# Linear attention's feed-forward: low halves of the hidden units on VectorE instead of GpSimd

**Profile.** The page is one execution under the profiler, slowest core; times in us unless marked ns, Lnnn a source line. Parts: engine busy times, 40 slices in busy tenths (PEclk is TensorE's granted clock), DMA queues, the critical chain, the costliest instruction groups (busy, mean ns, idle before and its releaser), DMA issues. The chain is left out here.

```text
span 2554.4 us, 44878 instructions
## 1 busy us (share of the span) xinstructions
PE 2424.0 (95%) x15716; PEld 2123.1 (83%) x15716; DVE 1908.1 (75%) x4702; ACT 1285.9 (50%) x2871; POOL 341.0 (13%) x331
## 2 busy tenths in 40 slices
PE   7999999999999999999999899987999999789997
PEld 5999999999999999999998788874777667668887
DVE  6777777777777777777777777876677776469997
ACT  3555555555555555555555333334555555245553
POOL 6600000000000000000220233331222222120000
PEclk9999999999999999999999999996999999899999
DMA  5312112112111121121210111121001110121111
GB/s 177 132 55 70 52 48 77 52 47 76 54 73 50 50 77 49 50 77 51 100 66 25 36 54 34 46 62 65 29 32 40 44 32 20 48 72 36 54 38 46
DMA packets 83577, 146.78 MB, mean 57 GB/s; under 512 B 6456, under 2 KB 60136, under 8 KB 83312
## 3 DMA queue, kind: packets, MB, share of 16 engines
q1 hardware_dynamic: 79920, 133.44, 14.7%
q0 software_dynamic: 3520, 11.54, 1.4%
HBM read 61.02 MB, written 16.83 MB: 30 GB/s over the span
## 5 line engine op out<-in xcount | busy, mean ns | idle before, releaser
L781 ACT ACTIVATE att_probs<-att_probs,att_neg_top 128x128 f32<-128x128 f32 (+3 forms) x512 | 283.3, 555 | 265.8 <-DVE att_neg_top L840 262.8
L840 DVE CUSTOM_DVE_ANT_0 att_probs<-att_work,keep_causal 128x128 f32<-128x128 f32 (+3 forms) x512 | 227.5, 487 | 73.5 <-PE att_work L67 62.6
L72 DVE TENSOR_TENSOR att_probs_tl<-att_work,att_probs_th 128x384 fp32r<-128x384 f32 (+1 forms) x384 | 206.0, 591 | 4.4 <-ACT att_probs_th L793 4.4
L65 PE MATMUL attf_proj<-moef_first_hTh,attf_staged 128*128 128x512 f32 x512 | 200.8, 392 | 3.9 <-DVE att_vl L72 2.6
L67 PE MATMUL attf_proj<-moef_first_hTh,attf_staged 128*128 128x512 f32 x512 | 202.4, 395 | 0.0
L66 PE MATMUL attf_proj<-moef_first_hTl,attf_staged 128*128 128x512 f32 x512 | 202.0, 395 | 0.0
L761 ACT ACTIVATE att_qkTh<-attf_proj 128x512 fp32r<-128x512 f32 x256 | 148.8, 587 | 88.4 <-PE attf_proj L67 88.4
L793 ACT ACTIVATE att_probs_th<-att_work 128x384 fp32r<-128x384 f32 (+1 forms) x384 | 174.1, 532 | 23.7 <-PE att_work L669 23.4
L72 DVE TENSOR_TENSOR att_qkTl<-attf_proj,att_qkTh 128x512 fp32r<-128x512 f32 x256 | 164.9, 682 | 19.1 <-ACT att_qkTh L761 19.1
L669 PE MATMUL att_work<-keep_ident,att_probs 128*128 128x128 f32 x1280 | 164.3, 276 | 9.9 <-DVE att_probs L848 9.8
L848 DVE TENSOR_SCALAR att_probs<-att_probs,att_inv_total 128x128 f32<-128x128 f32 (+3 forms) x512 | 170.0, 396 | 4.5
(11 more groups left out here) (541 smaller groups left out, 7206.9 us busy)
## 6 DMA issues: line engine op xcount, KB each, us to landing
attf_staged<-moef_arena SPq DMA_DIRECT2D x128, 512.0 KB, 2.9
attf_x_in<-in_x_dram SPq DMA_DIRECT2D x8, 512.0 KB, 5.5
attf_raw<-in_wqk_dram POOLq DMA_DIRECT2D x16, 256.0 KB, 3.2
attf_x_res<-in_x_dram SPq DMA_DIRECT2D x8, 512.0 KB, 5.0
x<-attf_raw SPq DMA_DIRECT2D x8, 512.0 KB, 3.2
moe_residual<-x SPq DMA_DIRECT2D x8, 512.0 KB, 4.3
x<-moey_rows SPq DMA_DIRECT2D x8, 512.0 KB, 3.2
spf_residual<-x SPq DMA_DIRECT2D x8, 512.0 KB, 4.6
```

The costliest lines, as they stand in the source:

```text
L65: nc.tensor.matmul(out, still[0], moving[0], start=start, stop=False, **kw)
L72: return nc.vector.tensor_tensor(out, whole, high.bitcast(F32), ALU.subtract)
L781: nc.scalar.activation(row, row, ACT.Exp, bias=neg_top[:, i:i + 1], scale=-1.0, accum_out=total[:, i:i + 1]).then_inc(exp_done.sem, 1)
L840: nc.vector.tensor_tensor_reduce(out=probs[:, off[i]:off[i + 1]], in0=work[:, bank, col:col + n], in1=keep["causal"][:, S - n:S], scale=-s ...
```

**Old kernel.**

| what | value |
|---|---|
| profiled execution | 2556.1 us, span 2554.4 us |
| busy in the whole span: TensorE, VectorE, ScalarE, GpSimd | 2424.0, 1908.1, 1285.9, 341.0 us |
| busy in 1890 to 1950 us, a stretch of 60 us in the stage: TensorE, VectorE, ScalarE, GpSimd | 55.79, 45.89, 32.22, 15.98 us |
| granted clock of TensorE in that stretch | 1.00 of full speed |
| `act_low` on GpSimd, 48 in all (24 on each lane) | 1.29 us each (medians of both lanes) |
| GpSimd idle before them, until ScalarE's high half | 193.8 us on one lane, 162.9 us on the other |
| TensorE idle before `down`, until `act_low` | 7.7 us in all, after 2195 us |
| VectorE's square root steps on 128x4 between the units (L140, L141) | 0.16 us as a rule, up to 1.16 us |

**Reference program.**

```python
h = rmsnorm(x, norm1_w)
x = x + _gla(h, wq, wk, wv, gk_w1, gk_w2, gk_b, wg, gnorm_w, wo)
h2 = rmsnorm(x, ffn_norm_w)
ffn = jax.nn.silu(h2 @ w_gate) * (h2 @ w_up) @ w_down
return x + ffn
```

**Change tried.** The low half of a hidden unit is computed by VectorE, by the same helper that makes its other low halves. That of unit c - 1 stands ahead of the product (`hidden`) of unit c, and that of unit 5 behind the low halves of the next batch's input (`low_half`); in the step in which no batch is coming it stands behind the low half of the attention's output (`out_low`), and in the last step behind the product of unit 5. GpSimd keeps the scaling and shifting of rows and the scaling of the gate.

```diff
@@ GpSimd
-            def act_low(ln, i, c):
-                pool.wait_ge(ln.fh_done.sem, ln.fh_done.after(i, c + 1))
-                src = ln.t1[:].rearrange("p t d -> p (t d)")[:, (c % 2) * 512:(c % 2 + 1) * 512]
-                nc.gpsimd.tensor_tensor(ln.act[1][:, c % 2, :], src, ln.act[0][:, c % 2, :].bitcast(F32), ALU.subtract).then_inc(ln.fl_done.sem, 1)
-
             for now, back, coming, later in steps():
-                if back:
-                    act_low(*back, 0)
                 if coming:
                     scale_rows(*coming)
-                if back:
-                    act_low(*back, 1)
-                if coming:
                     shift_rows(*coming)
-                if back:
-                    act_low(*back, 2)
                 if now:
                     scale_gate(*now)
-                if back:
-                    for c in range(3, ki):
-                        act_low(*back, c)
@@ VectorE
+            def act_low(ln, i, c):
+                dve.wait_ge(ln.fh_done.sem, ln.fh_done.after(i, c + 1))
+                at = slice((c % 2) * 512, (c % 2 + 1) * 512)
+                low(nc, ln.act[1][:, c % 2, :], ln.t1[:].rearrange("p t d -> p (t d)")[:, at], ln.act[0][:, c % 2, :]).then_inc(ln.fl_done.sem, 1)
+
             def hidden(ln, i, c):
+                if c:
+                    act_low(ln, i, c - 1)
                 dve.wait_ge(ln.sg_done.sem, ln.sg_done.after(i, c + 1))
@@
                 if coming:
                     low_half(*coming, 1)
+                if back and coming:
+                    act_low(*back, 5)
                 if back and not now:
                     hidden(*back, 5)
+                    act_low(*back, 5)
@@
                 if now:
                     out_low(*now)
                 if back and now and not coming:
+                    act_low(*back, 5)
                     sum_up(*back)
```

**Forecast.** TensorE was taken to set the pace, without slack behind late low halves. Six steady steps losing 12 us and the step with no batch coming 3.5 us summed to 15.5 us: 2572 us predicted, range 2561 to 2580.

**Outcome.** The kernel after takes 2570.42 us (median of 4 runs, 2568.91 to 2575.89) against 2557.24 us before (4 runs), 13.2 us slower. The profiled execution has a span of 2567.0 us where the one before had 2554.4.

What follows compares the result with a forecast made beforehand.

Steps and rivals of the forecast that it cites:

- not VectorE's load: Steady step: TensorE, busy 93%, sets the pace; VectorE has a quarter of its time free, so low-half readiness counts.
- Unit 3's low half, behind the state updates: Steady step: ready at about 1951.8 while TensorE wants it at 1951.05, costing about 0.75 us.
- Unit 5's low half, behind the coming input's: Steady step: ready at about 1961.1, TensorE at its product at 1960.0, both plus the slip; about 1.2 us more.
- Each of six steady steps loses about 2 us: 12 us: Six steady steps: two late low halves make TensorE, without slack, lose about 2 us each, 12 us together.
- The step with no batch coming: Unit 4's low half waits for row scaling; down products of units 4 and 5 delay later TensorE work: about 3.5 us.
- The last step gains and loses about as much: Last step of the stage: gains and losses were to be about equal, adding nothing to the forecast.
- The way to 2553 us: Strongest way to the other side: VectorE runs far enough ahead for both low halves to come in time; about 2553 us.
- the returned stalls: VectorE's state updates, without GpSimd subtracting: 4.00 us to about 3.1, about 0.95 us per stall, three in a step.

**Why the prediction was right.**

The main cause: in VectorE's program order a few low halves of hidden units stand behind other work, and come after the moment at which TensorE wants them; TensorE, which has no slack there, waits: for low halves 18.8 us in all, where it waited 3.3 us before. Moving only those low halves forward, with all 48 subtractions still on VectorE, brought the kernel from 2570.42 back to 2556.86 us, a ratio of 0.9995 (0.9986 to 1.0005) to the kernel before the change. A steady step below is one of the six in which the attention of one batch, the feed-forward of the one before and the input of the next are all worked on; lengths of steps are those at the full granted clock.

- **What counts is when each low half is ready, "not VectorE's load".** Right. VectorE is busy for 46.2 us of a steady step after the change and 44.4 us before; the kernel with the low halves moved forward has the same 46.3 us in a step of 58.3 us, which is even less than the 58.47 us before the change.
- **Unit 3's low half, behind the state updates, was to cost 0.75 us a step.** It costs 0.6 us: with it put between the second and the third update the step fell from 60.14 to 59.54 us. TensorE's wait for it was 0.55 to 0.58 us. The updates did fall from 4.00 to 3.08 us, as foreseen; at 4.00 us the low half would have come 0.92 us later.
- **Unit 5's low half, behind the coming input's, was to cost 1.2 us a step.** It costs 1.23 us: put ahead of them, the step fell from 60.14 to 58.91 us, and the kernel to 2563.34 us. TensorE's wait for it was 0.96 us; the other 0.3 us are in its busy time (54.41 and 54.11 us). The mechanism is right and the closeness in part luck: the moment at which TensorE would want the low half was set half way between two products 3 us apart, and the prediction's own times, 1961.1 and 1960.0 us, differ by 1.1 us and not by 1.2.
- **"Each of six steady steps loses about 2 us: 12 us."** A step lost 1.68 us, and the six together came out 10.6 us longer (361.6 against 351.0 us; two of them stood at a granted clock of 0.97, before only one). The two costs add to 1.83 us; the kernel with every low half moved forward shows that the rest of the change gives some 0.17 us a step back (58.3 against 58.47 us), which the sum had left out.
- **The step with no batch coming was to lose 3.5 us.** It lost 3.58 us (45.29 against 41.71 us). As foreseen, the low halves of units 4 and 5 stand there behind the attention's gating and behind its output's low half, and TensorE waits 4.08 and 2.97 us for them; with the two moved forward TensorE's waits in this stretch were 4.0 us shorter in all, and the stretch fell from 45.29 to 39.68 us. Before, TensorE waited there 2.07 us for the scaled rows, 1.15 us for a low half and 0.89 us for the state updates; the first and the last wait are gone after the change. So the waits grew by 2.9 us, and the other 0.6 us are TensorE's busy time (30.55 against 29.91 us). The prediction gave 3.5 us without a working: that it came so close is in part luck.
- **"The last step gains and loses about as much" failed.** The step lost 1.5 us: from its first hidden product to the sum of its feed-forward and the attention's output it takes 28.23 us after the change and 26.76 us before. There VectorE computes the next stage's row statistics between the products of units 0 and 1, unit 0's low half now stands behind them, and TensorE waits 1.69 us for it. The gain that was set against this did not reach the end: TensorE no longer waits 0.60 us for unit 4's low half, and 1.01 instead of 1.57 us for unit 5's, but in both kernels the sum starts only when VectorE is through with low halves of the next stage's weights, and these now stand behind unit 5's low half. No run moved a low half in this step, so this reading of its 1.5 us is argued from the timelines and not shown.
- **The way to 2553 us, in which the returned stalls let both low halves come in time, did not come true.** The state updates were 0.92 us shorter, but unit 3's low half was still 0.55 to 0.58 us late, and unit 5's depends on the coming input's high half from ScalarE, for which VectorE waits 2.36 us, however far ahead it runs.

The predicted loss was 15.5 us and the measured one 13.2 us. In the two profiled executions, 12.6 us apart, the six steps lost 10.6 us, the step with no batch coming 3.6 us, and all that follows it 2.3 us, of which 1.5 us are the last step: 16.5 us. The rest of the difference has nothing to do with low halves: the first steady step's state updates began 3.9 us earlier after the change, behind a stretch in which the granted clock was 0.91 against 0.80 before. Five of the six profiled kernels, the one before among them, stood at 0.77 to 0.82 there, and so the 3.9 us are put down to that one execution; why the clock differed stays open. Single times thus say little on a few microseconds (the kernel before alone spreads from 2551.98 to 2560.93 us), and with unit 3's low half moved alone the gain of 0.6 us a step stands in the trace but not in the time, 2571.65 us.

The stalls that the sum drew on were read from the state updates: one of the six, each of which reads two tensors in SBUF, took up to 1.41 us beside a GpSimd subtraction, and after the change, with no subtraction on GpSimd, all take 0.48 to 0.49 us. The Trainium skill, page "SBUF — State Buffer", section "Summary: rules for kernel authors", says that when a VectorE instruction has two SBUF inputs and a GpSimd instruction reads SBUF, the second one to issue is fully blocked until the first finishes. The trace agrees: among the updates from 1948.06 us on in the kernel before, the slow one began 0.21 us after the beginning of the GpSimd subtraction of 1.33 us and ended 0.28 us after its end, and its 1.40 us are the 0.48 us of an update and 0.92 us of waiting.

**What to carry to other kernels.**

When work moves to an engine that has time to spare, ask of each result when its consumer wants it, and what stands ahead of it in the new engine's program order; an engine with a quarter of its time free can still deliver late. Place each result in front of work that waits for something later or that nobody waits for, and check the first and last steps of a loop on their own, since another order holds there. And compare single steps at the same granted clock: here they tell 0.6 us apart, where whole runs differ by several, and where the same 400 products at the beginning of the stage took 61.92 us in one profiled execution and 69.53 us in another, at granted clocks of 0.91 and 0.77.

**What the runs showed of the hardware that was not expected.**

Taking the subtractions from GpSimd did not end the stalls on VectorE; it moved some into the subtractions themselves. Unit 1's low half now meets GpSimd's scaling and shifting of rows. From VectorE's timeline of the kernel after, unit 0's low half, the product of a unit and unit 1's low half:

```profile
1937.61 0.68 DVE L72 TENSOR_TENSOR spff_actl<-gla_t,spff_acth 128x512 fp32r<-128x512 f32 x1
1938.21 0.68 DVE L2322 TENSOR_TENSOR gla_t<-gla_t,gla_X 128x512 f32<-128x512 f32 x1
...
1939.74 1.37 DVE L72 TENSOR_TENSOR spff_actl<-gla_t,spff_acth 128x512 fp32r<-128x512 f32 x1
```

And GpSimd's timeline of the same stretch:

```profile
1937.78 2.79 POOL L1796 TENSOR_TENSOR glal_pre<-glal_pre,glal_rows 128x1024 f32<-128x1024 f32 x1 [52.75 <-DVE glal_pre L156]
1940.64 2.73 POOL L1800 TENSOR_TENSOR glal_pre<-glal_pre,glal_rows 128x1024 f32<-128x1024 f32 x1
1943.33 2.41 POOL L1792 TENSOR_TENSOR gla_area<-gla_area,gla_gnorm 128x1024 f32<-128x1024 f32 x1
```

Unit 1's low half takes 1.37 us instead of 0.68, and ends 0.54 us after the row scaling does (1940.57 us). The two row instructions take 2.79 and 2.73 us, where they took about 2.41 before the change; each of them began while a low half ran on VectorE (unit 0's until 1938.29 us, unit 1's until 1941.11 us). So both engines lose. The product of a unit, which has one operand in PSUM (`gla_X`), ran in its usual 0.68 us in the midst of the row scaling. TensorE did not wait for unit 1's low half in a steady step, and so this cost it no time here.
